# Attention inside a transformer block: PV of two steps issued together

## The diff under test

PV of step k-1 came behind the scores of every step k. Now it is issued behind the scores of even steps only, for two steps at once: behind step k come PV of k-2 and of k-1. The odd steps have scores alone, so that between one pair of PVs and the next TensorE's program has the scores of two steps, sixteen matmuls. The number of matmuls, the rings, the four slots of `probs` and the programs of the other engines are unchanged.

```diff
                     if k == 0:
                         if not first:
+                            values(p * PAIR - 2, PAIR - 2)
                             values(p * PAIR - 1, PAIR - 1)
-                    else:
-                        if (k - 1) % NT == 0:
+                    elif k % 2 == 0:
+                        if (k - 2) % NT == 0:
                             pe.wait_ge(vh_ok, 2 * p + b + 1)
                             if not first or b == 1:
                                 pe.wait_ge(cx_ok, 2 * p + b)
+                        values(p * PAIR + k - 2, k - 2)
                         values(p * PAIR + k - 1, k - 1)
...
             pair(H // 2 - 1, last=True)
+            values(H * NT - 2, PAIR - 2)
             values(H * NT - 1, PAIR - 1)
```

## The computation

```python
h = _layernorm(x) * (1 + ca) + sa                      # x: (1, 2048, 128)
q, k, v = h @ Wq + bq, h @ Wk + bk, h @ Wv + bv         # 16 heads of 8, q and k rotated
scores = jnp.einsum('bhqd,bhkd->bhqk', q, k) / jnp.sqrt(HD)
probs = jax.nn.softmax(scores, axis=-1)
ctx = jnp.einsum('bhqk,bhkd->bhqd', probs, v)
x = x + ga * ctx
x = x + gb * experts(_layernorm(x) * (1 + cb) + sb)
```

## Where the time went without the edit

| what | before |
|---|---|
| median of 3 runs | 932.7 us (932.36 to 932.99) |
| span of the profiled execution | 932.9 us |
| TensorE busy | 890.1 us (95%) |
| VectorE busy | 761.9 us (82%) |
| ScalarE busy | 584.6 us (63%) |
| 300 to 400 us: TensorE, VectorE, ScalarE busy | 100.00, 87.81, 72.59 us |
| 300 to 400 us: granted TensorE clock | 1.00 |
| chain that ended last: PV L906, scores L932 and L862 | 26%, 25%, 23% of the span |

### Profiler output for the unedited kernel

The page is one execution under the profiler, slowest core; times in us unless marked ns, Lnnn a source line. Parts: engine busy times, 40 slices in busy tenths (PEclk is TensorE's granted clock), DMA queues, the critical chain, the costliest instruction groups (busy, mean ns, idle before and its releaser), DMA issues.

```text
span 932.9 us, 16668 instructions
## 1 busy us (share of the span) xinstructions
PE 890.1 (95%) x4712; PEld 307.5 (33%) x4712; DVE 761.9 (82%) x1433; ACT 584.6 (63%) x1139; POOL 67.6 (7%) x99
## 2 busy tenths in 40 slices
PE   6678999999999999999999999999999999969998
PEld 4311233233323233333333323233333332244665
DVE  4999888888888888888888888888888885038666
ACT  3400577777777777777777777777777778952221
POOL 4880000000000000000000000000000000020000
PEclk9955899999999999999999999999999999979999
DMA  5360201010202010102010101010101010000000
GB/s 166 125 155 1 52 1 52 1 52 2 52 1 51 0 51 1 51 1 51 1 51 5 46 5 46 7 44 8 43 13 38 1 26 2 1 1 0 12 12 24
DMA packets 19762, 29.15 MB, mean 31 GB/s; under 512 B 3782, under 2 KB 14664, under 8 KB 19472
## 3 DMA queue, kind: packets, MB, share of 16 engines
q1 hardware_dynamic: 18428, 25.90, 10.6%
q10 hardware_dynamic: 1300, 2.82, 0.9%
HBM read 24.32 MB, written 4.19 MB: 31 GB/s over the span
## 4 chain that ended last, share of the span: by engine, by line
PE 85%; DVE 6%; issue 5%; ACT 3%; DMA 0%; POOL 0%; DVEq 0%; ACTq 0%
PE ps L906 26%; PE ps L932 25%; PE ps L862 23%; PE ps L994 3%; ACT probs L488 3%; PE ps L984 2%; PE ps L985 2%; PE ps L875 1%; DVE m_part L683 1%; PE ps L975 1%; DVE probs L607 1%; DVE probs L610 1%; DVE probs L612 1%; DVE stats L551 0%; DMA x_sb<-_attn_hidden_states_dram 0%
## 5 line engine op out<-in xcount | busy, mean ns | idle before, releaser
L638 DVE TENSOR_REDUCE m_part<-ps 128x1 f32<-128x512 f32 x948 | 593.3, 683 | 82.5 <-PE ps L862 81.7
L488 ACT ACTIVATE probs<-ps 128x512 f32<-128x512 f32 x1024 | 529.4, 604 | 185.6 <-PE ps L932 185.4
L932 PE MATMUL ps<-e_q,e_k 128*128 128x512 bf16 x1024 | 383.1, 383 | 1.3 <-issue 1.3
L862 PE MATMUL ps<-m_k,m_q 96*128 96x512 bf16 x948 | 362.0, 382 | 0.5 <-DVE m_part L683 0.5
L906 PE MATMUL ps<-probs,v_head 128*32 128x512 f32 x2048 | 272.8, 605 | 0.7 <-ACT probs L488 0.6
L932 PEld LDWEIGHTS ps<-e_q,e_k 128*128 128x128 bf16 x1024 | 98.5, 98 | 294.0 <-ACT probs L488 205.5
L862 PEld LDWEIGHTS ps<-m_k,m_q 96*128 96x128 bf16 x948 | 92.5, 98 | 105.0 <-DVE m_part L638 47.1
L906 PEld LDWEIGHTS ps<-probs,v_head 128*32 128x32 f32 x2048 | 40.3, 108 | 93.4 <-ACT probs L488 87.6
L520 ACT ACTIVATE probs<-ps 128x512 f32<-128x512 f32 x32 | 19.1, 597 | 63.5 <-PE ps L985 63.5
L891 PE MATMUL ps<-m_k,m_q 96*128 96x512 bf16 x76 | 38.9, 621 | 15.9 <-DMA m_k<-qk_split_scratch 9.8
L375 POOL COPY v_head<-v_sb 128x128 f32 (+1 forms) x16 | 4.6, 290 | 562.4 <-PE ps L906 562.3
(11 more groups left out here) (128 smaller groups left out, 301.1 us busy)
## 6 DMA issues: line engine op xcount, KB each, us to landing
m_q<-qk_split_scratch SPq DMA_DIRECT2D x48, 96.0 KB
e_q<-qk_split_scratch SPq DMA_DIRECT2D x48, 96.0 KB
e_k<-qk_split_scratch SPq DMA_DIRECT2D x48, 96.0 KB
m_k<-qk_split_scratch SPq DMA_DIRECT2D x45, 96.0 KB
qk_split_scratch<-parts SPq DMA_DIRECT2D x8, 384.0 KB, 2.8
x_sb<-_attn_hidden_states_dram SPq DMA_DIRECT2D x4, 256.0 KB, 5.0
probs<-in_cos_dram ACTq DMA_DIRECT2D x1, 1024.0 KB, 6.6
probs<-in_sin_dram ACTq DMA_DIRECT2D x1, 1024.0 KB, 8.5
```

The lines of the kernel that those rows point to most:

```text
L488: nc.scalar.activation(probs[:, k % PSLOTS, j * BANK:(j + 1) * BANK], ps[:, exp_bank(q, last), :], ACT.Exp, scale=SCALE).then_inc(p_done, 1)
L638: nc.vector.tensor_reduce(m_part[:, b, k % NT, j:j + 1], ps[:, MB + (before + j) % RING, :], AX_X, ALU.max).then_inc(m_done, 1)
L862: mm(ps[:, MB + n % RING, :], m_q[0:SCORE_ROWS, b, k * P:(k + 1) * P], m_k[0:SCORE_ROWS, b, j * BANK:(j + 1) * BANK], start=True, stop=Tru ...
L932: mm(ps[:, exp_bank(q, last), :], e_k[:, b, (k % NT) * P:(k % NT + 1) * P], e_q[:, b, j * BANK:(j + 1) * BANK], start=True, stop=True).the ...
```

## A guess before measuring

A loop through TensorE and VectorE was taken to bound the kernel: two steps 6.23 us against 5.70, +0.53 over 118 pairs, +62 us; per-head operations +12, last 19 steps zero. Forecast 1006 us, range 990 to 1017.

## Measured

The kernel now needs 4.9% more time.

| what | before | after |
|---|---|---|
| median | 932.5 us (932.1 to 933.0, 4 runs) | 978.9 us (978.9 to 979.4, 4 runs) |
| ratio to before | | 1.0492, 95% interval 1.0477 to 1.0507 |
| span of the profiled execution | 932.9 us | 977.4 us |
| TensorE busy, granted clock | 95%, 0.959 | 94%, 0.959 |
| VectorE busy | 761.9 us (82%) | 752.5 us (77%) |

The account below looks back on a forecast made before the run.

Parts of the forecast that it names:

- the last maximum score would come to wait for the fifth reduction: Middle stage, two paired steps: three banks make the last maximum score wait for reduction five, not a step's first.
- VectorE would run dry during the longer gap: Middle stage, during two PVs in a row: VectorE idles about 1.25 us per two steps instead of 0.72.
- a loop through VectorE that sets each step: Middle stage before the change: reduction, last maximum score, PV, next score, next reduction form a loop of 2.85 us.
- 4 x 0.62 + 0.89 = 3.37: Paired steps: us from first reduction to last maximum score, four reductions plus the wait from the fifth's start.
- The 0.89 us: Kernel before: from the step's first reduction's start to the waiting last maximum score's start, 402.15 to 403.04.
- The 0.62: Time in us for each VectorE reduction, from four maximum scores reduced in 2.48 us.
- 0.89 + 0.31 + 1.00 + 0.65 = 2.85: Step before, in us: reduction to last maximum score, to PV, to next score, to next reduction; equals measured step.
- Two PVs were put at 1.9 us: Paired steps: both PVs in a row, estimated from the single 1.00, the second saving one switch between matmul kinds.
- 0.65 and 0.31: Paired steps, in us: 0.65 until VectorE restarts after the PVs; 0.31 from last maximum score to PV.
- the small operations of each head: Once a head, between reductions and now ahead of the fifth: with the normalisation perhaps 0.9 us, 15 heads, +12 us.
- zero for the last 19 steps: Last 19 steps, with no maximum and six banks: counted as no change.
- The way to a faster kernel that was named: Two PVs overlapping far more, 1.2 us for both: two steps 5.53, kernel some 912 us; faster given chance 0.03.

## Review

### Why the prediction was right in kind and wrong in size

**The main cause of the slowdown, 932.5 to 978.9 us.** With PV (the matmuls of probabilities by values) behind every second step, VectorE gets eight maximum scores (the banks that it reduces to row maxima) in one stretch and then none while two PVs run. The ring of banks between them holds three, so the last of the eight scores waits until the fifth reduction is done, the PVs wait behind that score, and VectorE runs out of work before the PVs end: 1.09 us idle in every 5.96 us, where two steps had 0.72 in 5.70. With reductions over half the columns the paired kernel took 912.2 us and the wait of its maximum scores' weight loads for VectorE fell from 194.7 to 2.2 us; the unpaired kernel with the same half reductions took 931.5 us, unchanged. With two banks in the ring in place of three the paired kernel took 1051.7 us. So the wait through the ring costs the paired kernel some 67 us (978.9 less 912.2), and with that wait gone the pairing gains 19 (912.2 against 931.5).

**Right: direction, and the mechanism of the paired kernel.** That the last maximum score would come to wait for the fifth reduction, and that VectorE would run dry during the longer gap, is what the trace shows. The account of the kernel before, a loop through VectorE that sets each step, was wrong, and the size went wrong with it.

The Trainium skill, Perfetto Trace Analysis, section Identifying Performance Opportunities, says that a gap which repeats on the engine that should be saturated can mean too little SBUF or PSUM for the next tile. The trace agrees on the gap and on PSUM: VectorE's idle time is 1.09 us in the regular pair with three banks and 1.68 with two. VectorE is not the engine with the highest busy share here, though (77%, TensorE 94%).

**Wrong: the term "4 x 0.62 + 0.89 = 3.37", from the first reduction to the last maximum score.** It measured 3.14, and the 0.23 over 118 pairs is 27 us, the size of the miss: it takes 1006 to 979. The term was wrong in both its parts.
- The 0.89 us from a reduction's start to the score that waits for it was read from the kernel before as set by the reduction. There TensorE's own order set the score's start: the exponential score ahead of it started at 402.82 and the next could follow 0.22 later, at 403.04, whatever VectorE did. Its weights were loaded at 402.89, 0.74 after the reduction's start (402.15) and 0.15 ahead of the score's turn:

```profile
402.82 0.38 PE L932 MATMUL ps<-e_q,e_k 128*128 128x512 bf16 x1
402.89 0.10 PEld L862 LDWEIGHTS ps<-m_k,m_q 96*128 96x128 bf16 x1 [0.19 <-DVE m_part L638]
```

With half reductions the unpaired step stayed at 2.84 us, which shows that the reduction did not set it. In the paired kernel the wait stands free: the fifth reduction starts at 410.60 (408.20 + 4 x 0.60), and the weights and the score that it frees at 411.34, 0.74 later.
- The 0.62 was a group's 2.48 us divided by four. The record of the last reduction runs 0.09 us past the next one's start, so the pitch is (2.48 - 0.69) / 3 = 0.60.

So 4 x 0.60 + 0.74 = 3.14. The prediction took a sum that came out right (0.89 + 0.31 + 1.00 + 0.65 = 2.85 for one step) for a proof that the loop through VectorE set the step. But those four were differences between start times that follow one another from one reduction to the next, so they add up to the step whatever sets it. With 0.74 in place of 0.89 the loop would take 2.70, an estimate from the same rows: VectorE was 0.15 us ahead, and only the longer stretch of scores made it the limit.

**Close: the other terms of a pair.** Two PVs were put at 1.9 us and took 1.86, which is 5 us less over 118 pairs; 0.65 and 0.31 came out as 0.64 and 0.32.

**Right: the small operations of each head.** Put at 0.9 us a head, 12 us in all (15 x 0.9 would be 13.5); the trace has 0.91 in 14 heads, 13 us. Moving the two operations of the normalisation behind the fifth reduction, nothing else, gave back 4.2 us (974.7 in place of 978.9 us). The operations of the head's maximum, 0.60 of the 0.91, were not moved in a run; their share is read from the traces alone.

**Nearly right: zero for the last 19 steps.** They cost about 1.5 us. Left out were the 2 us of the pair that, once in two heads, takes 0.28 us longer because the program begins its rings anew. These and the PVs' 5 us nearly cancel.

**The way to a faster kernel that was named** was PVs that overlap far more, 1.2 us for two, and some 912 us. They took 1.86. That the paired kernel with half reductions came to 912.2 us is chance: its two PVs took 1.86 as well. What the pairing gains there comes from elsewhere, as the last section shows.

### What to carry to other kernels

Grouping work of one kind on an engine that runs in order gives its neighbours work in bursts; set the burst (here eight reductions) and the gap (two PVs) against the ring's depth before counting what the grouping saves. A sum of differences between start times, taken once round a step, gives the step whatever sets it; a run that halves one engine's work tells whether that engine does. Side work of a neighbour belongs behind the item that frees the last buffer of a burst: there the 0.31 us a head cost nothing, ahead of it the whole.

### What the hardware showed that was not expected

Going from scores to PV and back costs TensorE 0.23 us. A score follows a score after 0.22 us, but a PV follows a score after 0.31; the second of two PVs adds 0.86 us, but a single one holds the next score up for 1.00. (0.31 - 0.22) + (1.00 - 0.86) = 0.23, and with half reductions two steps took 5.45 us paired against 2 x 2.84 unpaired, 0.23 less. Over 118 pairs that would be 27 us; 19.4 were measured. By the traces of these two runs some 8 us are lost in the pairs that take longer than the regular ones: they add up to 16.5 us over in the paired run and 8.3 in the unpaired one.

The Trainium skill, TensorEngine Tiling (Array Packing), section Key Properties, says that a change of tiling mode drains TensorE. The rows agree in that they show a cost at each change between the full-width scores and the 32-column PV matmuls (0.23 us for both ways); they do not show that it is the drain.

A TensorE that is busy 95% before and 94% after, in a kernel that lost 5%, shows how little that share tells: in the paired kernel 0.60 us pass between two maximum scores that wait, and the records of one maximum score (0.39) and one exponential score (0.38) cover all of it, where two scores that wait for nothing take 0.44.
